# Turned maxima in another bank, and background work in the middle of the steps

### Which function is being tuned?

```python
x = x + attn(layernorm(x))          # q, k, v = x @ W + b; q, k rotated; softmax(q k / sqrt(8)) v; @ Wp + bp
x = x + xattn(layernorm(x), ctx)    # q from x, k and v from the context (77 rows); softmax; @ Wo.T + bo
x = x + ffn(layernorm(x))           # top 2 of 8 experts: gelu(x W1 + b1) W2 + b2, weighted by softmax; layer norm
```

### What was edited?

The turned maxima move from the bank SM to the upper half of AV. Turning them no longer waits for the residual; they are turned ahead of the second half of the values. Turning the sums waits for the residual in place of the copy of the maxima. The first half of the values, whose filler writes the upper half of AV, now also waits for the copy of the next step's maxima.

Items move: `rq` and `rk` of groups 2 to 7 from turn 3 to turn 1 of their steps (steps 0, 1, 5, 6, 11, 12, 18, 19, 26, 27, 34, 35), `v` of groups 2 to 7 likewise (steps 4, 8, 14, 21, 29, 37), `log` of groups 0 to 3 likewise (steps 24, 32, 40, 48), `x3t` of group 4 from turn 2 to turn 1 (step 54), and `pos` of groups 0 to 3, with the count behind it, from turn 3 of steps 25, 33, 41, 49 to turn 1 of the step after. Their scatters stay in the same steps. In turn 1 `log` stands before `q2`, and `pos` before `q` and `rq`.

The low parts of q2 and k2 release their bank themselves; the marker copy and two semaphores go, and the parking transfers wait for the release.

```diff
@@ -119,13 +119,13 @@
             put(xnt, 1 if g >= 4 else 0, "xnt", g)
             for k, names in enumerate((("q", "rq"), ("k", "rk"))):
                 put(made + k, 1, names[0], g)
-                put(made + k, 3, names[1], g)
+                put(made + k, 1, names[1], g)
                 job(made + k, "sum", (g, k))
                 job(made + k + 1, "high", (g, k))
                 job(made + k + 2, "low", (g, k))
                 job(made + k + 2, ("park_q", "park_k")[k], g)
             job(max(free, made + 3), "spread", g)
-            put(free + 3 if g >= 4 else free + 1, 3, "v", g)
+            put(free + 3 if g >= 4 else free + 1, 1, "v", g)
         if g + 4 < NG:
             job(own + 2, "load_x", g + 4)
         need = CROSS_STEP[g * GS] - AHEAD
@@ -146,21 +146,21 @@
         if last >= LATE:
             put(last + 3, 0, "x3t", g)
             put(last + 3, 2, "log", g)
-            chosen = last + 4
+            marked = chosen = last + 4
         elif g >= NG - 4:
-            put(last + 3, 2, "x3t", g)
+            put(last + 3, 1, "x3t", g)
             put(last + 4, 0, "log", g)
-            chosen = last + 5
+            marked = chosen = last + 5
         else:
             put(last + 4, 1, "x3t", g)
-            put(last + 5, 3, "log", g)
-            chosen = last + 6
+            put(last + 5, 1, "log", g)
+            marked, chosen = last + 6, last + 7
         if chosen < NS:
-            job(chosen, "mark", g)
-            put(chosen, 3, "pos", g)
+            job(marked, "mark", g)
+            put(chosen, 3 if marked == chosen else 1, "pos", g)
             job(chosen, "count", g)
             for i in range(GS):
-                job(chosen + 1 + i // 2 if g >= NG - 4 else chosen + 2 + i, "scatter", (g, i))
+                job(chosen + 1 + i // 2 if g >= NG - 4 else chosen + 1 + i, "scatter", (g, i))
     return items, jobs
 
 
@@ -240,7 +240,6 @@
         ebaser, iota8 = etab[:, 0, :], etab[:, 1, :]
         rowid = sb("rowid", [P, SEQS, TOPK], I32)
         half = sb("half", [P, GS])
-        free_mark = sb("free_mark", [P, 1])
 
 
         xin = sb("xin", [P, XB, GS, D])
@@ -351,8 +350,9 @@
         W = [pb(f"W{i}", [P, 512]) for i in range(2)]
         SUM = (S[0], S[1], ST[0], ST[1])
 
-        SUMS = AV[:, 0:2 * L]
-        PROJ, MAXT, TURNED, ROWS = SM[:, 0:D], SM[:, 0:64].bitcast(BF16), SM[:, 0:2 * L], SM[:, 0:L]
+
+        SUMS, MAXT = AV[:, 0:2 * L], AV[:, 2 * L:2 * L + 64].bitcast(BF16)
+        PROJ, TURNED, ROWS = SM[:, 0:D], SM[:, 0:2 * L], SM[:, 0:L]
 
 
         s_ready = sem("s_ready")
@@ -394,8 +394,6 @@
         s_route = sem("s_route")
         s_k2hi = sem("s_k2hi")
         s_q2hi = sem("s_q2hi")
-        s_k2lo = sem("s_k2lo")
-        s_q2lo = sem("s_q2lo")
         s_xn1 = sem("s_xn1")
         s_parts = sem("s_parts")
         s_x1 = sem("s_x1")
@@ -561,11 +559,13 @@
                 spread("k", k_parts, ks[:, g % 2, :, :], g, False, SELF_STEP)
 
             def park_q2(g):
-                sp.wait_ge(s_q2lo, g + 1)
+                bank, c = item("q2", g)
+                sp.wait_ge(s_wf[bank], c)
                 park("q2", q2_parts, q2part[:, :, :], g)
 
             def park_k2(g):
-                sp.wait_ge(s_k2lo, g + 1)
+                bank, c = item("k2", g)
+                sp.wait_ge(s_wf[bank], c)
                 park("k2", k2_parts, k2part[:, :, :], g)
 
             def spread_q2(g):
@@ -725,6 +725,8 @@
                 if m == 0:
                     if st.at:
                         pe.wait_ge(s_ot, st.at)
+                    if near(st, 1):
+                        pe.wait_ge(s_nmt, st.at + 2)
                     dense(3, AV[:, 2 * L:4 * L])
                 pe.wait_ge(s_exp, NJ * st.at + 2 * m + 2)
                 v = va2 if st.cross else va
@@ -739,15 +741,11 @@
 
             def maxima_turned(st):
                 pe.wait_ge(s_max, NJ * st.at + NJ)
-                if st.at >= 3:
-                    pe.wait_ge(s_res, st.at - 2)
                 tr(MAXT, nmp[:, st.at % 2, :, :].rearrange("p j c -> p (j c)"), idb[:, :]).then_inc(s_maxt, 1)
 
             def sums_turned(st):
                 pe.wait_ge(s_ot, st.at + 1)
-                if st.at + 2 < NS:
-                    pe.wait_ge(s_nmt, st.at + 3)
-                else:
+                if st.at:
                     pe.wait_ge(s_res, st.at)
                 for m in range(2):
                     last = tr(TURNED[:, m * L:(m + 1) * L], ots[:, m * L:(m + 1) * L], idf[:, :])
@@ -844,9 +842,10 @@
                 background(st, 0)
                 if before:
                     dense(3, AV[:, 2 * L:4 * L])
-                    values(before, 1)
                 if near(st, 1):
                     maxima_turned(near(st, 1))
+                if before:
+                    values(before, 1)
                 background(st, 1)
                 shifted(st, 1, after)
                 if before:
@@ -1200,15 +1199,11 @@
                 elif name == "k2":
                     dve.wait_ge(s_k2hi, g + 1)
                     V.scalar_tensor_tensor(k2part[:, 1, :], w[:, 0:CTOK], bqk2[:, 1:2], k2part[:, 0, :],
-                                           ALU.add, ALU.subtract).then_inc(s_k2lo, 1)
-                    dve.wait_ge(s_k2lo, g + 1)
-                    V.tensor_copy(free_mark[:, :], half[:, 0:1]).then_inc(s_wf[bank], 1)
+                                           ALU.add, ALU.subtract).then_inc(s_wf[bank], 1)
                 elif name == "q2":
                     dve.wait_ge(s_q2hi, g + 1)
                     V.scalar_tensor_tensor(q2part[:, 1, :], w[:, :], bqk2[:, 0:1], q2part[:, 0, :],
-                                           ALU.add, ALU.subtract).then_inc(s_q2lo, 1)
-                    dve.wait_ge(s_q2lo, g + 1)
-                    V.tensor_copy(free_mark[:, :], half[:, 0:1]).then_inc(s_wf[bank], 1)
+                                           ALU.add, ALU.subtract).then_inc(s_wf[bank], 1)
                 elif name == "log":
                     choose(g, w, bank, c)
                 elif name == "pos":
```

### Where does the old version spend its time?

One profiled execution on the slowest core, in us unless ns is written; L12 is line 12 of the kernel. 1 busy time (PEld: TensorE's weight loads), 2 busy tenths in 40 slices (PEclk: granted clock), 3 DMA queues, 4 the chain that ended last, 5 costly groups with the idle time before them and its releaser, 6 DMA issues.

```text
span 740.5 us, 22182 instructions
## 1 busy us (share of the span) xinstructions
PE 591.3 (80%) x7693; PEld 422.7 (57%) x7695; DVE 397.5 (54%) x1341; ACT 336.0 (45%) x867; POOL 336.5 (45%) x464
## 2 busy tenths in 40 slices
PE   4549888889888887998899979861598888888791
PEld 2325555555655654665566656631598778778630
DVE  3457776766675674564564535225254444444365
ACT  1215556565645555545554543321254444444333
POOL 4406352624428427325334364445744434343455
PEclk9859999999999999768996975555699999999987
DMA  4340412230762403202103120002221111111182
GB/s 119 108 113 16 125 59 88 69 117 25 218 190 81 114 16 102 92 16 75 36 16 86 57 79 17 29 16 65 59 66 52 55 53 53 50 53 54 52 233 78
DMA packets 74424, 55.62 MB, mean 75 GB/s; under 512 B 9024, under 2 KB 70981, under 8 KB 74338
## 3 DMA queue, kind: packets, MB, share of 16 engines
q1 hardware_dynamic: 69954, 45.92, 21.9%
q0 software_dynamic: 4384, 8.53, 3.3%
HBM read 33.62 MB, written 19.23 MB: 71 GB/s over the span
## 4 chain that ended last, share of the span: by engine, by line
PE 50%; DVE 23%; issue 9%; POOL 5%; DVEq 4%; another core or an unknown queue 3%; ACT 2%; DMA 2%; SPq 1%; POOLq 0%; ACTq 0%
DVE nmp L1150 9%; PE AV L928 6%; PE S L916 6%; PE AV L736 5%; PE W L784 5%; PE ST L711 4%; PE AV L833 3%; DVEq L1379 3%; PE ST L717 2%; PE SM L765 2%; PE SM L753 2%; DVE onorm L1161 2%; PE S L679 2%; PE SM L744 1%
## 5 line engine op out<-in xcount | busy, mean ns | idle before, releaser
L1150 DVE TENSOR_REDUCE nmp<-S 128x4 bf16<-128x512 f32 (+1 forms) x256 | 142.1, 577 | 99.6 <-PE S L679 60.4
L964 ACT ACTIVATE prob<-ST 128x512 f32<-128x512 f32 (+1 forms) x256 | 138.5, 592 | 90.1 <-PE ST L717 76.2
L1084 ACT ACTIVATE va<-S,b1s 128x128 f32<-128x128 f32 x288 | 82.2, 368 | 101.8 <-PE S L916 95.7
L1591 POOL DMA_INDIRECT expert_out<-va,prob x72 | 71.0, 986 | 94.9 <-DVE va L1406 78.7
L916 PE MATMUL S<-va 128*128 128x128 f32 x576 | 82.0, 286 | 18.9 <-DVE va L1394 17.5
L736 PE MATMUL AV<-prob,va 77*32 77x128 f32 (+1 forms) x2048 | 94.2, 308 | 0.0
L711 PE MATMUL ST<-nmt,onesr 32*77 32x128 bf16 (+1 forms) x1024 | 82.9, 235 | 8.9 <-DVE nmp L1150 5.6
L916 PEld LDWEIGHTS S<-va 128*128 128x128 f32 x576 | 71.6, 195 | 27.4 <-DVE va L1394 25.8
L711 PEld LDWEIGHTS ST<-nmt,onesr 32*77 32x77 bf16 (+1 forms) x1024 | 57.5, 112 | 49.6 <-issue 46.9
L1529 POOL DMA_INDIRECT routed<-pay,dest x64 | 65.5, 1023 | 22.3 <-issue 16.3
L1494 POOL TENSOR_SCALAR ve<-mv 128x1 f32<-128x1 f32 x64 | 15.0, 234 | 127.8 <-DVE mv L1184 127.5
(11 more groups left out here) (189 smaller groups left out, 1199.6 us busy)
## 6 DMA issues: line engine op xcount, KB each, us to landing
prob<-routed SPq DMA_DIRECT2D x72, 65.0 KB, 1.8
qs<-q_parts SPq DMA_DIRECT2D x32, 128.0 KB
ks<-k_parts SPq DMA_DIRECT2D x32, 128.0 KB
q2s<-q_parts SPq DMA_DIRECT2D x32, 128.0 KB
va<-expert_out SPq DMA_DIRECT2D x16, 256.0 KB, 4.1
k2s<-k_parts SPq DMA_DIRECT2D x32, 77.0 KB
xin<-x SPq DMA_DIRECT2D x8, 256.0 KB, 3.2
q_parts<-rpart SPq DMA_DIRECT2D x8, 256.0 KB
```

The source lines that it names most:

```text
L964: act.activation(prob[0:st.keys, j, :], ST[j % 2][0:st.keys, :], ACT.Exp, scale=SCALE).then_inc(s_exp, 1)
L1084: last = act.activation(ht[:, k, q, :], S[k][:, q * P:(q + 1) * P], ACT.Gelu, bias=b1s[:, bass.ds(b + q, 1)])
L1150: V.tensor_reduce(nmp[:, st.at % 2, row_tile(p), 0:NB], S[p % 2][:, 0:NB * st.keys].rearrange("p (b k) -> p b k", b=NB), AX.X, ALU.max, ne ...
L1591: pool.indirect_dma_start(out=expert_out, out_offset=bass.IndirectOffsetOnAxis(ap=xr[:, c % ROUND, D + 1:D + 2].bitcast(U32), axis=0), in_ ...
```

### How long did it take before?

| | |
|---|---|
| three runs | 739.36, 739.8, 742.78 us; median 739.8 |
| profiled execution | 742.37 us, of which the span from first to last instruction is 740.5 us |
| TensorE busy | 591.3 us (80% of the span) |
| VectorE, ScalarE, POOL busy | 397.5, 336.0, 336.5 us |
| mean granted TensorE clock | 0.871 of full speed |
| steps | from about 56 to 493 us of the span |

### What was predicted before the run?

TensorE sets the pace and loses time to waits in its ping-pong with VectorE. Seven terms sum to -8.8 us, clock -1.4, together -10.2: 732.2 for the profiled execution, 730 us against the median, range 716 to 742.

### What happened to the run time?

Faster: a run takes 2.3% less time than it did.

| | before | after |
|---|---|---|
| median (lowest to highest of 4 runs) | 740.38 us (739.36 to 742.78) | 721.99 us (719.54 to 726.41) |
| ratio, 95% interval | | 0.9765 (0.9735 to 0.9794) |
| profiled execution, its span, mean clock | 742.37, 740.5 us, 0.871 | 726.41, 724.6 us, 0.869 |

A forecast was written before the change was run, and what follows sets the result against it.

The forecast's parts named there:

- term 1: Attention steps: TensorE's wait for the residual before turning the maxima goes; -13 us, bounds -9.5 to -15.8.
- term 2: Second rope products moved to the middle of 12 steps: end waits return, VectorE's product delays the third maximum; +5.9 us.
- ends' cover: Background at step ends hid the wait for the last maximum; moving rq, rk returns 0.36 us in 8 self steps, +2.9.
- 3, v: Values of v moved to the middle of six steps: end waits return, projection waits and idle in steps 29, 37 shrink; -3.0 us.
- the hold: TensorE's signals seem held while POOL issues indirect transfers; v's product placed inside saves 1.9 us in step 37, 1.0 in 29.
- 4, router: Moved log, pos and one x3t: log's end wait returns (+1.4), placing delays the third maximum (+1.6); +3.0 us.
- 5, low parts: Low parts of q2 and k2 release their bank without the marker copy: 0.17 us, 16 times; -2.7 us.
- 6, the new wait: TensorE waits for ScalarE's copy of the turned maxima before the values; 0 us, or +3.5 if the copy sticks out.
- 7, queues and clock: Scatters starting earlier on POOL may meet a second block, +1 us; less idle in steps 29 and 37 saves clock, -1.4.
- rival of the recovering clock: Fewer waits keep TensorE at 2.4 GHz in the two mixed stages; -14 us, so 716 us; chance 0.17.
- rival of toggling clock: Idle gathered at step ends drops the stages from 100 to 200 us to clock 0.77; +18 us, 748 us; chance 0.10.
- sign of being wrong: Among the signs that would show the forecast wrong: a clock below 0.95 before 200 us.

The follow-up runs named there:

- unused tile: After with the one-column marker tile still allotted but used by nobody; ratio to before 0.9796 (728.84 us), then 0.9781 (724.75 us).
- bank alone: Before with only the turned maxima in AV ahead of the values' second half and the new wait; no item moved, marker copy kept; 729.76 us, 0.9831.
- only v moved: After with rq, rk and the router's items (x3t, log, pos) back at their old places; 721.44 us, ratio to before 0.9728.
- 16 copies: After with the marker tile allotted and its copies run behind the low parts, releasing nothing and waited for by nothing; 729.38 us, ratio to before 0.9858.
- third occasion: Measuring session with before (739.88 us), after (723.15), and after with idle marker copies, with the tile kept, or with a third scatter.
- first occasion: Measuring session with before (742.68 us), each of the change's three parts alone in before, and after with the marker tile kept.
- router back: After with the router's x3t, log and pos back at their old steps and turns; 729.23 us, ratio to before 0.9764.
- low parts alone: Before with only the low parts releasing their bank, and marker copy, tile and two semaphores gone; 735.54 us, 0.9908.
- moves alone: Before with only the items moved (rq, rk, v, log, pos, x3t), maxima still turned in SM behind the residual; 741.90 us, 0.9993.

### Why was the prediction right, and where it was off?

The forecast's main mechanism held and the time lies in the range, 8 us below the forecast. The five measurements of after, with or without the unused tile, give 15 to 18 us. At full clock the four with a companion give -9.4, -12.4, -9.0 and -10.9, on average -10.4; the terms without the clock summed to -8.8. At half level after has 178.3 us on average over 26 runs and before 192.2 over 47: 13.9 us less, worth 5.6 us at 0.40, where I had -1.4. So 1.6 us were missing in the terms, behind errors that partly cancel, and 4.2 in the clock; with 0.27 per microsecond it would be 3.3 and 2.4. That the time lies in the range is owed to term 1; that it lies 8 us below the forecast, to the clock, of which the terms explain little, and to the smaller cost of term 2.

**1, the maxima's wait** (-13): -12.1 (standard error 0.6). Right.

**2, rq and rk** (+5.9): the step that failed. The ends' cover was worth what I said in the steps that I counted: 0.31 to 0.51 us each, 2.8 in seven of the eight (step 0 is at half clock), where I had 2.9 for all. It was worth 0.27 and 0.16 in steps 11 and 19 too, where I had nothing, and 0.14 to 0.16 come back in three of the steps behind. But the 0.25 x 12 = +3.0 for VectorE's second product sticking out measured at most 0.01 in ten of the twelve steps. I set it against TensorE's block alone and forgot that the first product stood ahead of the third maximum before too. In cross steps 27 and 35 the move does cost 0.74, and the next step, where a scatter meets the block in any case, gives 0.55 back; with the router's items back it is 0.63 and next to nothing.

**3, v** (-3.0): the size can be read, most of the reason was wrong. No run moves v by itself; bank alone and only v moved differ by v and the low parts. At full clock that is 5.4 us (on two occasions, standard error 1.3), where terms 3 and 5 have 5.7. By steps at clock 1.00 v's six steps and those behind them are 2.9 us shorter (without steps 9, 30 and 38, and the low parts' 0.19 taken off). But steps 29 and 37 give only 0.9 of it, where I had 2.9 for the hold. The change of bank alone takes their second block out of the scatters' way, with v still at the end. Step 37 in bank alone, to set beside the earlier trace rows:

```profile
284.43 0.98 POOL L1529 DMA_INDIRECT routed<-pay,dest  x1 [0.31 <-issue]
```

```profile
287.02 0.25 PE L712 MATMUL ST<-nmt,onesr 32*77 32x128 bf16 x2 [0.45 <-ACT prob L964]
...
288.86 0.33 PE L757 MATMUL SM<-idf,onorm 128*128 128x128 f32 x1
289.03 1.06 PE L786 MATMUL W<-wself,xnt 128*128 128x128 f32 x8
```

The transfer ends at 285.41, before the block, and no idle time stands before the turned rows. Steps 29 and 37 take 6.54 us each there (before: 9.15 and 10.21, part of it at half clock), and the scatters meet the blocks of steps 30 and 38 in their place (9.16 and 8.88, part of it at half clock). The projection's wait behind v only half went, to set beside the earlier trace rows; the first line is before over the whole span, for the earlier trace rows leave out the last step:

```profile
L765 PE MATMUL SM<-wcross,onormt 128*128 128x128 f32 x64 | 19.1, 388 | 0.9 <-ACT onormt L958 0.8
```

```profile
L763 PE MATMUL SM<-wcross,onormt 128*128 128x128 f32 x64 | 19.0, 386 | 2.3 <-ACT onormt L957 2.3
L763 PE MATMUL SM<-wself,onormt 128*128 128x128 f32 x64 | 16.8, 346 | 0.0
```

Gone in self steps (0.9 us), but cross steps have 2.3 us where they had 0.9: 0.31 in step 29, 0.53 in step 37 and 0.91 in step 58 are the new ones.

**4, router** (+3.0): 2.6 by steps; the time can't tell it. **5, low parts** (-2.7): 0.18 us each, as said; to set beside the earlier trace rows, in step 24 the maximum now follows directly:

```profile
202.28 0.75 DVE L1205 SCALAR_TENSOR_TENSOR q2part<-W,bqk,q2part 128x512 f16<-128x512 f32 x1 [0.40 <-ACT q2part L1013]
202.95 0.68 DVE L1149 TENSOR_REDUCE nmp<-S 128x4 bf16<-128x512 f32 x1
```

What was won before step 10 goes into the wait for k's rows. What I had not seen is the expert phase: it spans 162.2 us (513.3 to 675.5) for 164.6 (526.3 to 690.9), in code that the diff doesn't touch. Of these 2.4 us 1.7 come back with the 16 copies (163.9 against 162.2 on the third occasion). On the first occasion the kernels with them have 164.4 and 167.0, those without 163.9 both, so the size is not settled.

**6, the new wait** (0): never seen before the values. The rule of the Trainium skill that the prediction weighed here (PSUM — Partial Sum Buffer, § PSUM bank collisions raise a hardware error) makes it necessary; no run here has the kernel without it.

**7, queues and clock** (+1, -1.4): what the queues cost is seen where rq and rk are moved: in steps 27 and 35 a transfer falls on the block, and steps 29 and 30, and 37 and 38, are together 0.7 us longer in router back than with only v moved (part of it at half clock). What of this belongs to +1 and what to term 2 can't be told. The clock was the larger error. I priced only the long idle in step 37; after has 13.9 us less at half level than before (standard error 2.5). Holds set part of it: one more transfer per sequence adds 30.5 us at half level. Which part of the diff brings the 13.9 is open: bank alone has none of it (191.1 against 191.6), low parts alone 12.1, moves alone 4.5, bank and low parts with only v moved 6.2, each with a standard error of 3 to 5 us. The rival of the recovering clock (three quarters of 46 us in two stages) was too large: the stages at 300 and 400 us stand at 0.88 and 0.70. The rival of toggling clock didn't come: steps with end waits of 0.36 us stay at 1.00. One fall comes in the steps before 200 us, which I had named as a sign of being wrong. It follows a long wait, by the timeline and by the window around it:

```profile
114.51 0.28 PE L711 MATMUL ST<-nmt,onesr 32*128 32x128 bf16 x2 [1.86 <-DMA ks<-k_parts]
```

```profile
113.00:119.00 6.00, 4.49 (x73) 3.27 (x75) 1.72 (x5) 1.90 (x5) 1.60 (x3) 0.72 0.56 165
```

The wait alone does not settle it: at the same place 1.49 us are followed by a fall in bank alone, while 1.66 us in the low parts alone and 1.82 us with only v moved are not.

The rule of toggling by short waits (TensorE: Matmul & The Clock Gate, § A second HAM failure mode: psum-queue depth-cycling, in the Trainium skill) agrees with the trace of after as little as with that of before.

### What carries over to other kernels?

When background work moves, ask which work of its kind already stands at the new place: here a delay that was there once was not paid twice, while the cover that was left was paid in every moved step that could be read. Where the clock makes executions differ by more than the change does, compare steps at full clock between kernels, and give the clock a term and bounds of its own. An indirect transfer on POOL was paid by TensorE and VectorE as well, so look where it falls against the second block, and at the next step too: a hold that leaves one step can come back there.

### What was not expected of the hardware?

Sixteen copies of one column, executed long before a loop, made VectorE idle 1.8 instead of 0.2 us between two instructions of the loop, summed over 51 turns; kernels with the copies take 0.5 to 3.1 us longer for the phase than those without on the same occasion. The Trainium skill (Runtime: NRT & Kernel Launch, § Instruction fetch mechanics) says that engines fetch instructions ahead in blocks and that a taken branch to a target outside the fetched ones has to wait for its block. The runs agree as far as they go: the copies bring the idle time, and the tile's address doesn't; that it is this fetch was not tried.

The address shows elsewhere in the same loop. VectorE's copy of the weights, from 540 to 660 us, with the tile kept (third occasion) and in after:

```profile
L1388 DVE COPY va<-w1s 128x512 f32 x51 | 21.7, 426 | 6.5 <-issue 6.5
```

```profile
L1387 DVE COPY va<-w1s 128x512 f32 x51 | 22.4, 440 | 5.8 <-issue 5.8
```

In all kernels with the tile it takes 421 to 426 ns on average, in all without 435 to 445; the expert phase is the same (162.1 and 162.2 us).

One more indirect transfer of 0.97 us for each of 16 sequences, 15.5 us of POOL's time, cost 21.1 us of the whole: 9.3 at full clock, the rest by TensorE's clock, at 0.40 us for each of the 30.5 us more at half level.
